# Linear cross-attention and a top-2 expert layer: the order of five steps on ScalarE and VectorE changed

## What was changed

The first maximum and subtraction of the queries move from behind the gate to a place inside it, ahead of the two scalings that end it. The low half of the context product moves ahead of the first queries' sum. On ScalarE the high halves of `hwt` move ahead of the first queries' high half and the second exponential. In the loop over pairs the addition of the second projection (`finish_y`) moves ahead of the low half of `mm` at s = 6.

```diff
 # ScalarE
                     nc.scalar.activation(kc[:, HI, :, :], ps[:, KC_BANK:KC_BANK + 2, :], ACT.Copy,
                                          scale=1.0 / (S_K * S_C)).then_inc(kc_hi, 1)
-                    q_high(a, 0)
-                    q_exponent(a, 1)
                 if f:
                     for t in range(CC):
                         act.wait_ge(ht_ready, f.at(2, t + 1))
                         nc.scalar.activation(hwt[:, HI, :, t * P:(t + 1) * P],
                                              ps[:, HT_BANK[t], :].rearrange("p (j n) -> p j n", j=HC),
                                              ACT.Copy).then_inc(ht_hi, 1)
+                if a:
+                    q_high(a, 0)
+                    q_exponent(a, 1)
 # VectorE
-            def gate(f):
+            def gate(f, a):
...
                 assert n[0] == G_STEPS, n[0]
+                if a:
+                    q_subtract(a, 0)
                 dve.wait_ge(hc_done, f.at(2, 2))
                 for t in range(CC):
                     e = hw[:, t, :].rearrange("p (e r) -> p e r", e=E_N)
...
                 if f:
-                    gate(f)
+                    gate(f, a)
...
                 if a:
-                    q_subtract(a, 0)
-                    q_total(a, 0)
+                    if not f:
+                        q_subtract(a, 0)
                     dve.wait_ge(kc_hi, a.at(1, 1))
                     low(kc[:, LO, :, :], ps[:, KC_BANK:KC_BANK + 2, :], 1.0 / (S_K * S_C),
                         kc[:, HI, :, :]).then_inc(kc_split, 1)
+                    q_total(a, 0)
                     q_subtract(a, 1)
...
                     if a and s < PAIRS:
                         q_subtract(a, s)
+                    if f and s >= 3:
+                        finish_y(f, s - 3)
                     if a and s == 6:
                         dve.wait_ge(m_hi, a.at(1, 1))
                         nc.vector.tensor_tensor(mm[:, LO, :, :], mf, mm[:, HI, :, :], ALU.subtract).then_inc(m_split, 1)
-                    if f and s >= 3:
-                        finish_y(f, s - 3)
```

## The computation

```python
# cross-attention, per batch element: q = layernorm(x) and k = v = ctx, each 256 x 2048
qh = softmax((Wq @ q) per head, over the 64 rows of the head) * SCALE     # 8 heads
kh = softmax(Wk @ ctx, over the 2048 columns)
vh = Wv @ ctx
context = einsum('bhdn,bhen->bhde', kh, vh)
out = einsum('bhde,bhdn->bhen', context, qh)
out = Wo @ out + bo
out = out / max(sqrt(sum(out * out, axis=1)), 1e-12) * g * sqrt(256)
x = x + out
# expert layer, on z = layernorm(x), rows of 2048
weights, sel = top_k(softmax(z @ gate_w.T), 2)
weights = weights / sum(weights)
x = x + sum_e w_full[:, e:e+1] * (z @ lora_A[e].T @ lora_B[e].T)
```

## Where the time went without the edit

| what | value |
| --- | --- |
| time, median of 3 runs | 2269.0 us (2268.45 to 2269.13) |
| the profiled execution, its own time | 2268.77 us |
| its span in the profile | 2267.0 us |
| TensorE busy | 2135.0 us (94%) |
| VectorE busy | 1694.3 us (75%) |
| GpSimd busy | 1121.3 us (49%) |
| ScalarE busy | 1003.7 us (44%) |
| mean granted clock of TensorE | 0.985 |

### Profiler output for the unedited kernel

One profiled execution on the slowest core, in us unless ns is written; L12 is line 12 of the kernel. 1 busy time (PEld: TensorE's weight loads), 2 busy tenths in 40 slices (PEclk: granted clock), 3 DMA queues, 4 the chain that ended last, 5 costly groups with the idle time before them and its releaser, 6 DMA issues.

```text
span 2267.0 us, 41412 instructions
## 1 busy us (share of the span) xinstructions
PE 2135.0 (94%) x17264; PEld 1473.3 (65%) x17264; DVE 1694.3 (75%) x2728; ACT 1003.7 (44%) x1393; POOL 1121.3 (49%) x802
## 2 busy tenths in 40 slices
PE   4689999999999999999999999999999999999996
PEld 1456667767576676667767576776757667666774
DVE  5677868778686877868778696877868687786862
ACT  5445344453544445353454534445353444535430
POOL 0074472636546264562636547264653627447263
PEclk8799999999999999999999999999999999999998
DMA  9357475775747567474765747468474856747450
GB/s 301 113 112 144 110 176 112 169 148 117 159 107 177 112 149 163 108 165 106 180 138 126 154 113 180 108 159 168 98 166 102 192 114 149 145 112 173 75 131 38
DMA packets 695691, 315.50 MB, mean 139 GB/s; under 512 B 668880, under 2 KB 669264, under 8 KB 687184
## 3 DMA queue, kind: packets, MB, share of 16 engines
q1 hardware_dynamic: 695504, 312.86, 61.2%
HBM read 111.48 MB, written 33.55 MB: 64 GB/s over the span
## 4 chain that ended last, share of the span: by engine, by line
DVE 40%; PE 40%; ACT 8%; DMA 5%; issue 4%; POOL 3%; SPq 1%; POOLq 0%; DVEq 0%; ACTq 0%
PE ps L867 10%; PE ps L868 9%; PE ps L869 9%; DVE qmx L720 6%; DVE ke L724 5%; DVE qsum L730 5%; DVE kx L585 5%; DMA kq<-kx 4%; PE ps L915 4%; PE ps L911 4%; PE ps L912 3%; DVE opnd L585 3%; ACT ke L461 3%; DVE ct_m L837 2%; ACT kx L456 1%
## 5 line engine op out<-in xcount | busy, mean ns | idle before, releaser
L355 POOL TENSOR_TENSOR ke<-ke,qrcp 128x1024 f32<-128x1024 f32 x128 | 248.4, 1941 | 450.2 <-DVE qrcp L736 450.2
L461 ACT ACTIVATE ke<-ke 128x1024 f32<-128x1024 f32 x128 | 135.3, 1057 | 465.3 <-DVE ke L724 465.3
L867 PE MATMUL ps<-kq,ct_m 128*128 128x128 f16 (+1 forms) x1536 | 313.4, 237 | 17.6 <-DMA kq<-kx 16.8
L867 PE MATMUL ps<-xh,wb 128*128 128x256 f16 x1024 | 280.2, 274 | 41.2 <-DVE x2t L741 22.1
L868 PE MATMUL ps<-kq,ct_m 128*128 128x128 f16 (+1 forms) x1536 | 313.4, 237 | 0.0
L869 PE MATMUL ps<-kq,ct_m 128*128 128x128 f16 (+1 forms) x1536 | 312.6, 237 | 0.0
L867 PE MATMUL ps<-ct_m,kq 128*128 128x256 f16 x1024 | 278.9, 272 | 2.7 <-DVE ke L767 2.6
L869 PE MATMUL ps<-xh,wb 128*128 128x256 f16 x1024 | 279.8, 273 | 0.0
L868 PE MATMUL ps<-xh,wb 128*128 128x256 f16 x1024 | 279.8, 273 | 0.0
L869 PE MATMUL ps<-ct_m,kq 128*128 128x256 f16 x1024 | 279.0, 273 | 0.0
L868 PE MATMUL ps<-ct_m,kq 128*128 128x256 f16 x1024 | 279.0, 272 | 0.0
(11 more groups left out here) (153 smaller groups left out, 5375.5 us busy)
## 6 DMA issues: line engine op xcount, KB each, us to landing
stage<-in_x SPq DMA_DIRECT2D x32, 1024.0 KB, 5.9
x2t<-in_xt SPq DMA_DIRECT2D x64, 512.0 KB, 4.8
out<-x2t SPq DMA_DIRECT2D x64, 512.0 KB, 5.3
stage<-in_ctx SPq DMA_DIRECT2D x30, 1024.0 KB, 6.8
wb<-in_aT SPq DMA_DIRECT2D x1, 4096.0 KB, 17.4
x2t<-in_bT SPq DMA_DIRECT2D x2, 2048.0 KB, 15.5
kq<-kx SPq DMA_TRANSPOSE x256, 4.4
stage<-in_ctx SPq DMA_DIRECT2D x3, 512.0 KB, 6.2
```

The costliest lines, as they stand in the source:

```text
L355: nc.gpsimd.tensor_tensor(e, e, r, ALU.mult).then_inc(q_nrm, 1)
L461: nc.scalar.activation(two, two, ACT.Exp, scale=1.0 / (S_Z * S_W)).then_inc(q_exp, 1)
L867: nc.tensor.matmul(acc, l_hi, r_hi, start=first, stop=False)
```

## Expected

TensorE was taken to bound the kernel, busy 2135 of 2267 us. Of up to 45 us of waits (22.1, 19.1 and 4.2 us), a third was given back: 2269 - 30 = 2239 us, range 2222 to 2260.

## On the chip

The edit saved 1.6% of the run time.

The changed kernel takes 2232.4 us (median of 4 runs, 2231.36 to 2236.0) against 2268.7 us: 36 us less, a ratio of 0.9844 with a 95% interval of 0.9827 to 0.9861. 2239 us were forecast. The profiled execution is the longest of the four, 2236.0 us; its span is 2234.2 us.

A forecast was written before the change was run, and what follows sets the result against it.

The forecast's parts named there:

- TensorE bounds the kernel: Whole kernel: TensorE is busy 2135 of 2267 us, and the change removes no work.
- Up to 45 us of waits are open: TensorE's waits where the change acts: 45.4 us in all, 3.0 us per batch element, could go.
- The three waits: TensorE's waits for the second projection's addition (22.1 us), ranks' low half (19.1 us) and context product's low half (4.2 us).
- The addition, done 2.8 us earlier: Second projection's addition, put before a 2.82 us subtraction, is done 2.8 us earlier, so TensorE's 1.5 us wait goes.
- The ranks' low half, done 1.5 to 2 us earlier: Transposed ranks, high half moved up: low half done about 1.5 to 2 us earlier, against a 1.2 us wait.
- The context product's low half no longer waits for the first sum: VectorE, low half moved ahead of the first queries' sum: TensorE's wait for it, 4.2 us in all, is open to go.
- The maximum ahead of the gate's two products: First queries' maximum and subtraction run before the gate's two products (1.30 us), which fill VectorE's wait for the first exponential.
- The transposes did bear the later ranks: Transposes come after the second query pair, so they can bear a later gate; no size given.
- A third of the 45 us is given back: VectorE leaves the stage only about 1.5 us earlier, TensorE would come 3 us earlier and meets it at the outputs' pairs.
- The way to the other side: First queries' high half, behind the ranks, delays second exponential and GpSimd: net loss 0.7 us per element, 2280 us; slower 0.09.

## Looking back

### Why the prediction was right in its outcome, and where it was not

The main cause of the 36 us is that two of TensorE's waits had stood behind work that they did not need, once in each of 15 turns. Applied alone to the kernel before, the addition of the second projection ahead of the low half of `mm` brings 18.4 us (2250.3 us), and the high half of the transposed ranks ahead of the first queries' high half and the second exponential brings 23.9 us (2244.8 us). Both together bring 43.9 us (2224.8 us). The other two moves, the first queries' maximum inside the gate and the context product's low half ahead of the first sum, take 7.6 us of it back, which gives the 2232.4 us measured. Of these two the maximum gains 11.6 us, and the context product's low half costs 19.2 us.

Point by point:

- **TensorE bounds the kernel: right. Up to 45 us of waits are open: the right waits, but the ceiling was too low.** The three waits fell by 12.0, 16.5 and 4.2 us, 32.7 us together, and the span by 32.8 us. In the fastest kernel tried, which is the changed one with the first sum put back ahead of the context product's low half (2213.2 us), TensorE waits for 1.0 us in all between 300 and 1900 us, and the gain is 55.8 us. 6.9 us of it are busy time of TensorE, 2128.1 against 2135.0 us.
- **The addition, done 2.8 us earlier, loses its wait of 1.5 us: right for that wait.** In the changed kernel 0.7 us is back one pair later, where TensorE waits for the next addition. With the addition's move alone only 0.2 us is. The low half of `mm`, which now comes behind the addition, also became 0.6 us shorter (2.90 to 2.30 us), and that was not in the prediction.
- **The ranks' low half, done 1.5 to 2 us earlier, loses its wait of 1.2 us: right.** Counted from where the gate has its two experts' weights (1046.03 and 1032.93 us), it ended at 12.9 us before and at 10.9 us after; the wait's row went from 19.1 to 2.6 us.
- **The context product's low half no longer waits for the first sum, counted as a gain of up to 4.2 us: this step failed.** TensorE's wait of 0.3 us for it does go, but the first sum moves back, and behind it GpSimd's division, the first queries' high half, the second exponential and the second sum, one after the other. Changed back alone, this move is worth 19.2 us the other way (2213.2 against 2232.4 us); added alone to the kernel with the addition's and the ranks' moves, it costs 22.9 us (2247.7 against 2224.8 us). The prediction looked only at who waits for the low half, not at who waits for the sum that it displaces. The trace after shows it twice: VectorE waits 0.83 us for the context product's high half, because it now comes to it first, and 0.52 us for the second exponential, which the kernel before did not wait for. That is 1.35 us in each of 15 turns, 20 us, and both waits are gone where the first sum is put back.
- **The maximum ahead of the gate's two products fills VectorE's wait for the first exponential: right, but it had no term in the sum.** The kernel before idled 1.12 us there:

```profile
1050.84 1.22 DVE L730 TENSOR_REDUCE qsum<-ke 128x16 f32<-128x1024 f32 x1 [1.12 <-ACT ke L461]
```

  Alone on top of the addition's and the ranks' moves it brings 11.6 us (2213.2 against 2224.8 us). The transposes did bear the later ranks.
- **A third of the 45 us is given back because VectorE leaves the stage only 1.5 us earlier, so 30 us are gained: near the measured 36 us by luck, wrong in cause.** The addition's and the ranks' waits are 41.2 us of the 45. With these two moves and no other the kernel gains 43.9 us and no wait for an addition remains, so nothing is given back. What the changed kernel lacks against that is due to its own late sum. Taken one after the other, the measured terms are 43.9 us for the two moves, 11.6 us for the maximum, and 19.2 us lost by the context product's low half ahead of the sum: 36.3 us. The prediction had 41.2 us for the first, nothing for the second, 4.2 us gained for the third, and 15 us given back for a reason that did not act.
- **The way to the other side, first queries' high half and second exponential held back by the ranks: not that way.** They are held back in the changed kernel, but by the late sum: with the sum alone put back, and the ranks still first, the second sum follows the ranks' low half without a gap.

The ranks' move also protects against the sum's. With the ranks' high half back behind the first queries' high half, the changed kernel took 2271.3 us, no gain on before: ScalarE then idles 4.89 us for GpSimd's division with the ranks behind it, and TensorE waits 38.7 us for them. Of the 39 us that this costs, the longer waits make 27.4 (36.1 more for the ranks, 8.7 less for the addition); nearly 10 more are TensorE's busy time, 2145.0 against 2135.3 us, at a mean granted clock of 0.978 against 0.983.

The late first sum costs more than TensorE's waits show. With it put back, TensorE's idle time fell from 98.9 to 84.5 us and its busy time from 2135.3 to 2128.1 us, 14.4 + 7.2 = 21.6 us, as much as the span (2234.2 to 2212.6 us). The same matmuls run in both. In one turn a wait listed at 0.67 us in the changed kernel (in front of the matmul at 1210.06 us) set it back by 0.83 us against the same matmul of the kernel with the sum put back, so part of a wait is counted as busy time; how much of the 7.2 us that makes over the whole kernel stays open.

### What to carry to other kernels

On an engine that works through its list in order, this kernel suggests to price a move from both ends: what the moved instruction no longer waits for, and everything that waits, over other engines, for the one that is pushed back. Here a sum whose result goes through GpSimd and ScalarE before it returns to VectorE belonged ahead of a step for which TensorE waited only 0.3 us; and an instruction whose input is not ready yet (here the context product's low half, which needs the high half) should not stand ahead of one whose input is.

### What the runs showed of the hardware

The low half of `mm` is a subtraction on VectorE with both inputs in SBUF. It took 2.90 us in the kernel before and 2.30 us where the addition (0.6 us) went first. The cause can be read from GpSimd's timeline, here the subtraction `q_low` of the kernel before, and then of the kernel after:

```profile
1084.12 2.13 POOL L360 TENSOR_TENSOR kx<-ke,kx 128x1024 f16<-128x1024 f32 x1
```

```profile
1069.63 2.14 POOL L360 TENSOR_TENSOR kx<-ke,kx 128x1024 f16<-128x1024 f32 x1
```

VectorE's subtraction of the kernel before, and then of the kernel after:

```profile
1084.43 2.90 DVE L837 TENSOR_TENSOR ct_m<-ct_m 128x1024 f16<-128x1024 f32 x1
```

```profile
1070.54 2.31 DVE L843 TENSOR_TENSOR ct_m<-ct_m 128x1024 f16<-128x1024 f32 x1
```

Before, the two overlap from 1084.43 to 1086.25, 1.82 us, and 1.08 us of VectorE's instruction lies outside; after, they overlap from 1070.54 to 1071.77, 1.23 us, and again 1.08 us lies outside. The other instances of both kernels have the same 1.08 us outside, whatever the overlap, and so has the first of the kernel after, which still takes 2.90 us. So VectorE's instruction behaves as if it stood still until GpSimd's was done, and started later it simply stood still for less: the addition was done in time that the kernel before spent blocked. The Trainium skill, page "SBUF — State Buffer", section "Who interferes with whom", says that a VectorE instruction with two SBUF inputs contends with a GpSimd instruction that reads SBUF, that the ports which they share are an exclusive lock, and that the order of issue decides which of the two is blocked. The overlaps of this trace agree: VectorE's instruction came second, and 1.08 us of it is left in both cases. No run here took GpSimd's instruction away, so the standing still is read from the two overlaps and not shown by an experiment of its own.
